# Two masked convolutions on eight cores: five upper copies in the middle stage for eleven, mask products spread out, channel 1 two chunks behind

**Profiler page.** How to read it: one execution, slowest core, us unless ns; L and a number is a source line. 1 busy time by engine, 2 the same in 40 slices (tenths; PEclk the granted TensorE clock), 3 DMA queues, 4 the chain that set the end, 5 groups by cost and what they waited for, 6 DMA issues and landing times.

```text
span 394.4 us, 6408 instructions; the slowest of 8 cores (389.1 to 394.4 us)
## 1 busy us (share of the span) xinstructions
PE 360.7 (91%) x2267; PEld 241.7 (61%) x2267; DVE 284.1 (72%) x527; ACT 212.0 (54%) x288; POOL 145.0 (37%) x328
## 2 busy tenths in 40 slices
PE   8999999999998999938986918999997999999995
PEld 3997656888776666513443414555564677875694
DVE  3668465546799799926984254969779999997872
ACT  1114857747256167746789264177565455555542
POOL 1766687634665553940300000210401323232223
PEclk9999999969999899986999776999999999999999
DMA  7999999999961969998999732099983343333433
GB/s 166 318 322 329 328 331 333 331 323 333 338 215 39 252 127 215 214 258 218 243 284 272 162 126 106 2 238 247 249 213 136 139 168 145 147 131 136 167 135 109
DMA packets 16960, 84.24 MB, mean 214 GB/s; under 512 B 2208, under 2 KB 4896, under 8 KB 16160
## 3 DMA queue, kind: packets, MB, share of 16 engines
q1 hardware_dynamic: 16416, 67.06, 54.4%
q10 hardware_dynamic: 512, 16.77, 18.3%
HBM read 66.00 MB, written 34.59 MB: 255 GB/s over the span
## 4 chain that ended last, share of the span: by engine, by line
PE 61%; DVE 18%; DMA 14%; ACT 4%; issue 2%; POOL 0%; POOLq 0%; ACTq 0%; DVEq 0%
PE psum L1435 31%; PE psum L1499 22%; DMA big<-xs 14%; DVE store L1287 4%; PE psum L1520 3%; DVE bn L1013 3%; ACT store L966 2%; DVE store L1221 2%; PE psum L1369 2%; DVE big L1289 1%; DVE store L1265 1%; PE psum L1543 1%; DVE store L1166 1%; PE psum L1428 1%; PE psum L1367 1%
## 5 line engine op out<-in xcount | busy, mean ns | idle before, releaser
L1499 PE MATMUL psum<-store,wparts 128*128 128x448 f16 (+39 forms) x795 | 85.6, 256 | 3.4 <-DVE big L1282 3.3
L1499 PEld LDWEIGHTS psum<-store,wparts 128*128 128x128 f16 x795 | 58.1, 97 | 24.2 <-issue 4.3
L1319 PE MATMUL psum<-store,wparts 128*128 128x472 f16 (+10 forms) x264 | 54.5, 360 | 12.7 <-DVE edge_parts L1192 7.7
L847 ACT ACTIVATE store<-psum 128x320 f32<-128x320 f32 (+10 forms) x38 | 16.8, 442 | 75.7 <-PE psum L1435 74.5
L1021 DVE TENSOR_TENSOR store<-psum,store 128x640 f32<-128x640 f32 (+10 forms) x38 | 31.9, 839 | 33.0 <-ACT store L847 32.8
L1221 DVE SCALAR_TENSOR_TENSOR store<-store,sc,big 128x128 f32<-128x128 f32 (+13 forms) x27 | 31.6, 1191 | 30.6 <-DMA big<-xs 30.4
L1435 PE MATMUL psum<-store,bands 128*128 128x320 f32 (+36 forms) x174 | 50.5, 418 | 0.0
L1435 PE MATMUL psum<-store,edge_parts 128*128 128x320 f32 (+36 forms) x174 | 49.9, 413 | 0.3 <-PE psum L1369 0.3
L858 ACT ACTIVATE junk<-big,sc 128x2047 bf16<-128x2047 f32 (+1 forms) x26 | 49.5, 1902 | 0.4
L1319 PEld LDWEIGHTS psum<-store,wparts 128*128 128x128 f16 x264 | 26.7, 102 | 37.3 <-issue 19.9
L1013 DVE BATCH_NORM_STATS2 bn<-store 128x6 f32<-128x512 f32 (+4 forms) x88 | 44.7, 565 | 2.6 <-DMA store<-xl 2.4
(11 more groups left out here) (230 smaller groups left out, 541.2 us busy)
## 6 DMA issues: line engine op xcount, KB each, us to landing
out_u<-xu ACTq DMA_DIRECT2D x16, 1023.5 KB, 12.6
big<-xu SPq DMA_DIRECT2D x15, 1023.5 KB, 26.5
store<-xl SPq DMA_DIRECT2D x2, 1032.0 KB, 17.9
store<-xl SPq DMA_DIRECT2D x2, 968.0 KB, 27.9
store<-xl SPq DMA_DIRECT2D x2, 904.0 KB, 30.4
out_l<-big SPq DMA_DIRECT2D x2, 896.0 KB, 6.9
store<-xl SPq DMA_DIRECT2D x2, 840.0 KB, 28.3
big<-xs SPq DMA_DIRECT2D x2, 832.0 KB, 16.4
```

The lines of the kernel that those rows point to most:

```text
L1319: ins = T.matmul(out[:, t:t + cnt, o:o + width], wt, src[:, :, p0:p0 + width], start=b not in seen, stop=last_of[b] == n)
L1499: ins = T.matmul(out[r][:, t:t + cnt, k0:], wt, src[:, :, k0:], start=r not in started, stop=last_of[r] == j)
```

**Starting point.**

| | us |
|---|---|
| time, median of 3 runs (lowest to highest) | 397.37 (396.64 to 397.67) |
| the profiled execution: its own time | 396.3 |
| the profiled execution: span of its slowest core | 394.4 |
| spans of the eight cores | 389.1 to 394.4 |
| mean granted TensorE clock of the cores | 0.950 to 0.967 |

**Reference program.**

```python
def _L0_conv_ref(x, weight):
    causal_mask = jnp.tril(jnp.ones((H, W), dtype=bool))        # H = W = 2048
    xm = jnp.where(causal_mask, x, 0)
    y = conv_general_dilated(xm, weight[:, None], strides (1, 1),
                             padding=((5, R - 1 - 5), (5, S - 1 - 5)), feature_group_count=16)   # R, S = 6, 11
    return jnp.where(causal_mask, y, 0)
# _L1_conv_ref: the same with its own weight

def _gn(v, G=8, eps=1e-5):
    g = v.reshape(1, G, C // G, H, W)                            # C = 16
    m, s = mean and var of g over (2, 3, 4)
    return ((g - m) / sqrt(s + eps)).reshape(v.shape)

x = x + _L0_conv_ref(_gn(x), L0_weight)
x = x + _L1_conv_ref(_gn(x), L1_weight)
```

**Modification.** The list `UPS_SUMMED` loses two uppers, which VectorE then counts; the orders of loads, counts, reads and of `PLAN0` are written anew; channel 1's early chunks come two places behind channel 0's; one copy of an upper follows every ninth square, where it followed every third, so that 2 + 3 of the 16 copies are issued in the middle stage, where it was 2 + 9; the 32 small mask products are issued one ahead of each of as many large products from part 18 on, where several stood ahead of each large product of part 20; the hook comes after part 30 instead of inside part 31; the mask's load and the sums of two weight bands come a little later.

```diff
@@ -37,7 +37,8 @@
 
 F = (2, 3)
 F_MIN = min(F)
-EARLY = [(ch, q) for q in reversed(range(F_MIN, NQ)) for ch in range(CPG) if q >= F[ch]]
+LAG = 2
+EARLY = [(ch, q + ch * LAG) for q in reversed(range(F_MIN - LAG, NQ)) for ch in range(CPG) if F[ch] <= q + ch * LAG < NQ]
 NE = len(EARLY)
 LATE = [(ch, 0) for ch in range(CPG)] + [(ch, q) for ch in range(CPG) for q in range(1, F[ch])]
 NP0 = len(LATE)
@@ -48,7 +49,7 @@
 NUP = CPG * UP_PIECES
 NBIG = 5
 UP_LAST = 2
-UPS_SUMMED = (0, 1, 2, 3, 4, 5, 6, 7, 8, 9, 10, 13)
+UPS_SUMMED = (0, 1, 2, 4, 5, 7, 8, 10, 12, 13)
 UP_SHARED = 14
 UP_HALF = 2 * BNS
 UP_SHARE = 3 * BNS
@@ -101,10 +102,10 @@
 
 
 
-LOADS = "xxxxxxxxxxxxyxuxxyxuxuxuxyuxuxuxyuxuxuxyxxuuuuuu"
-COUNTS = "xxxxxxoxoxoxxoxxooyoxoxxoyoxoxoxoxoyoxoxooxoyoxmoxooxoyoxoxououoshaob"
-ACT_READS = "ooooooooUoooUoUoUooUoUooUooUoUooUooooUooUoUo"
-POOL_READS = "ddddddddddddmdmmdmdmmmdmmdmmdmmmdmmdmdmdmdmdmdmdmd"
+LOADS = "xxxxxxxxxxxyxxuxxyuxxuuuxxyuuxxuyxxuuxxyuuuxxuuu"
+COUNTS = "xxxxxxoxxooxoxxoyoxxooxxoyoxxoouoxxooyouoxxoyoxmoxouoxoxoyouooxoxsohab"
+ACT_READS = "ooooooooUooUooUoUoooUooUoooUooooUooUooUoUo"
+POOL_READS = "dddddddddddmmddmmdmdmmmmmdmdmmmdmdmdmdmdmdmdmdmddm"
 
 
 def decode(letters, **items):
@@ -131,8 +132,8 @@
 
 
 FIRST_PARTS = ACT_READS.count("o")
-HOOK_PART, HOOK_AFTER = 31, 3
-MASKS_PART, MASKS_AT = 20, 1
+HOOK_PART = 30
+MASKS_PART, MASKS_LAST = 18, 19
 
 COUNTED = [item for item in FIRST[:-UP_LAST] if item[0] == LOW or item[1] not in UPS_SUMMED]
 ALL_PARTS = [("out", n) for n in range(NEP)]
@@ -246,7 +247,7 @@
 
 UNITS = [("part", n) for n in range(NEP)]
 UNITS.insert(HOOK_PART + 1, ("stats0",))
-UNITS.insert(MASKS_PART + 1, ("masks",))
+UNITS.insert(MASKS_PART, ("masks",))
 UNITS += [("step0", s) for s in range(NS0)] + [("step1", n) for n in range(len(PARTS1))]
 
 
@@ -316,10 +317,10 @@
 
 
 PLAN0 = """
-    rWrsppfppprpfhgfwffpgfrxglhgplyrppgpufrpvhpplpgrpffopppAggfffgigoBhifkffkcYgpoggfipzlgffpppkhfggfolpgiZfkfodgggpffipkggfgogfiggfogkik
+    WrspphfhprflrwpflgpprppfupfgphfpgrppfflxfpggppvgrpfgyrhgppoAoipffggicflfkfkgzfofBpigfgfkYfhgoggdipfpgZfgkglpggfoipffgppkgogiffggkgoik
     """.replace(" ", "").replace("\n", "")
 
-UPPERS_FIRST, UPPERS_EACH = 2, 3
+UPPERS_FIRST, UPPERS_EACH = 2, 9
 
 
 def order0():
@@ -664,7 +665,6 @@
         @block.sync
         def _(sp):
             sp.dma_start(px, cst[:, 0:PX]).then_inc(s_px, 16)
-            sp.dma_start(c16[:, 0:MASK16], cst16[:, 0:MASK16]).then_inc(s_cst16, 16)
 
             def load_low(cq):
                 ch, q = cq
@@ -686,6 +686,8 @@
             for n, (what, which) in enumerate(FIRST):
                 if n == 1:
                     sp.dma_start(bands_all[:, 0:BANDS1_AT], w_bands[0]).then_inc(s_bands0, 16)
+                if n == 6:
+                    sp.dma_start(c16[:, 0:MASK16], cst16[:, 0:MASK16]).then_inc(s_cst16, 16)
                 if n == 7:
                     sp.dma_start(c32[:, :], cst[:, PX:]).then_inc(s_cst, 16)
                     sp.dma_start(bands_all[:, BANDS1_AT:2 * BANDS1_AT], w_bands[1]).then_inc(s_bands1, 16)
@@ -986,10 +988,6 @@
             V.tensor_scalar(SHIFT_ZEROS, SH_AG[:, 0:1], X_ZEROS / P / N_GROUP, None, ALU.mult)
             V.tensor_scalar(SHIFT_SQUARES, SH_AG[:, 0:1], SH_AG[:, 0:1], -X_ZEROS / P / N_GROUP, ALU.mult, ALU.mult)
             V.tensor_scalar(NEG_SHIFT, SH_AG[:, 0:1], -1.0, None, ALU.mult).then_inc(s_shift, 1)
-            dve.wait_ge(s_bands0, 16)
-            for ch in range(CPG):
-                V.tensor_tensor(wsum0[:, ch], bands[:, 0, ch, 0], bands[:, 0, ch, 1], ALU.add).then_inc(s_wsum0, 1)
-
             def tap_sums():
                 dve.wait_ge(s_cst, 16)
                 V.tensor_reduce(WMAX, taps, AX.X, ALU.max, apply_absolute_value=True)
@@ -1039,6 +1037,10 @@
                 link(V.tensor_scalar(SUMS[:, 3:4], SUMS[:, 3:4], EPS / P, None, ALU.add))
 
             for n_done, (what, which) in enumerate(DVE_FIRST):
+                if n_done == 1:
+                    dve.wait_ge(s_bands0, 16)
+                    for ch in range(CPG):
+                        V.tensor_tensor(wsum0[:, ch], bands[:, 0, ch, 0], bands[:, 0, ch, 1], ALU.add).then_inc(s_wsum0, 1)
                 if n_done == 12:
                     tap_sums()
                 if what == "out":
@@ -1369,16 +1371,6 @@
                 ins = T.matmul(psum[:, (PSUM_BANKS - 1) * BANK:], zeros[:, 0:P], zeros, start=True, stop=True)
             ins.then_inc(s_ps_zero, 1)
 
-            def mask_conv():
-                v = small_ps("masks", CPG * MC_COLS)
-                for ch in range(CPG):
-                    groups = [(0, [(0, 1, di, MT_OWN0 + 16 * di, 16) for di in range(2)] + [(0, 0, di, MT_NEXT0 + 8 * di, 8) for di in range(2)]),
-                              (MC_OUT1, [(1, 1, di, MT_OWN1 + 10 * di, 10) for di in range(2)] + [(1, 0, di, MT_PREV1 + 10 * di, 10) for di in range(2)])]
-                    for at, terms in groups:
-                        for layer, dj, di, m, n in terms:
-                            yield partial(T.matmul, v[:, ch * MC_COLS + at:ch * MC_COLS + at + n], bands[:, layer, ch, di, dj], mtaps[:, m:m + n],
-                                           start=(dj, di) == (1, 0), stop=(dj, di) == (0, 1))
-
             def part_plan(n):
                 k, t0, t1 = EPARTS[n]
                 ch, q = EARLY[k]
@@ -1401,6 +1393,18 @@
                 return [partial(T.matmul, out[r][:, t:t + cnt, k0:], wt, src, start=first_of[r] == j, stop=last_of[r] == j)
                         for j, (r, t, cnt, wt, src, k0) in enumerate(plan)]
 
+            def mask_conv():
+                v = small_ps("masks", CPG * MC_COLS)
+                for ch in range(CPG):
+                    groups = [(0, [(0, 1, di, MT_OWN0 + 16 * di, 16) for di in range(2)] + [(0, 0, di, MT_NEXT0 + 8 * di, 8) for di in range(2)]),
+                              (MC_OUT1, [(1, 1, di, MT_OWN1 + 10 * di, 10) for di in range(2)] + [(1, 0, di, MT_PREV1 + 10 * di, 10) for di in range(2)])]
+                    for at, terms in groups:
+                        for layer, dj, di, m, n in terms:
+                            yield partial(T.matmul, v[:, ch * MC_COLS + at:ch * MC_COLS + at + n], bands[:, layer, ch, di, dj], mtaps[:, m:m + n],
+                                           start=(dj, di) == (1, 0), stop=(dj, di) == (0, 1))
+
+            mask_terms = list(mask_conv())
+
             def part_ready(n):
                 k, t0, _ = EPARTS[n]
                 ch, q = EARLY[k]
@@ -1420,20 +1424,20 @@
                 if n == MASKS_PART:
                     pe.wait_ge(s_cst, 16)
                     pe.wait_ge(s_bands1, 16)
-                    terms = list(mask_conv())
-                per = -(-len(terms) // (len(matmuls) - MASKS_AT))
+                if n >= MASKS_PART:
+                    terms = mask_terms[:len(matmuls)]
+                    del mask_terms[:len(matmuls)]
                 for j, matmul in enumerate(matmuls):
-                    if j >= MASKS_AT:
-                        for term in terms[(j - MASKS_AT) * per:(j - MASKS_AT + 1) * per]:
-                            ins = term()
-                            if term is terms[-1]:
-                                ins.then_inc(s_mmc, 1)
-                    if n == HOOK_PART and j == HOOK_AFTER:
-                        pe.wait_ge(s_ones, 1)
-                        pe.wait_ge(s_sums0, 1)
-                        T.matmul(small_ps("stats0", 4), ones[:, :], SUMS, start=True, stop=True).then_inc(s_tot0, 1)
+                    if j < len(terms):
+                        ins = terms[j]()
+                        if n == MASKS_LAST and j == len(terms) - 1:
+                            ins.then_inc(s_mmc, 1)
                     ins = matmul()
                 ins.then_inc(s_emm, 1)
+                if n == HOOK_PART:
+                    pe.wait_ge(s_ones, 1)
+                    pe.wait_ge(s_sums0, 1)
+                    T.matmul(small_ps("stats0", 4), ones[:, :], SUMS, start=True, stop=True).then_inc(s_tot0, 1)
 
             def step0(s):
                 ch, q = STEPS0[s]
@@ -1523,6 +1527,7 @@
             for u in UNITS:
                 if u[0] == "part":
                     part(u[1])
+                    assert u[1] < MASKS_LAST or not mask_terms
                 elif u[0] == "step0":
                     step0(u[1])
                 elif u[0] == "step1" and u[1] < AHEAD:
```

**Outcome.** Change in run time: +1.1%.

| | before | after |
|---|---|---|
| time, median (lowest to highest), us | 397.25 (396.64 to 397.67) | 401.53 (400.37 to 402.5) |
| ratio, with its 95% interval | | 1.0108 (1.0069 to 1.0146) |
| span of the slowest core, us | 394.4 | 398.5 |
| spans of the eight cores, us | 389.1 to 394.4 | 391.8 to 398.5 |

The change makes the kernel 1.1% slower, 4.3 us, where 386 us were forecast.

A forecast was written before the change was run, and what follows sets the result against it. The middle stage was taken to be bound by DMA; 397.4 - 11 (TensorE idle) - 2 (work at the lower clock) - 1 (mask products) + 2.5 (late stores) = about 386 us, range 377 to 395 us.

The forecast's parts named there:

- That the middle stage is bound by DMA, and that fewer copies shorten it.: Middle stage, bound by DMA: six fewer upper copies give back 11 us of TensorE idle time and 2 us of clock.
- 27 us fit there, and I charge 2.5 us for stores that come late.: Last stage: six moved copies (27 us) fit at 320 to 350 us, DMA 0.36 busy; late stores cost 2.5 us.
- Spread out they should keep the clock; I credit 1 us.: Mask products, in a stretch with granted clock 0.89 worth about 3.3 us: spreading them keeps the clock; 1 us credited.
- The lag of channel 1 moves work and loads without removing any; nothing credited.: Channel 1's early chunks two places behind channel 0's: work and loads move, none is removed; nothing credited.
- The strongest way to the other side: Middle held by VectorE's order gains nothing; late stores and copies hold back last-stage output buffers: 400 us; slower overall 0.08.

**Why the prediction was wrong.**

**The main cause.** The six copies of upper pieces (`out_u<-xu`) taken out of the middle stage bought about 25 us there and cost about 19 us in the last stage, where they hold up the stores of `out_l`; the rest of the change, called the new orders here, cost about 6 us in the mean of the cores; and with the copies moved the slowest core lies further behind the others. With the copies alone moved in the old kernel, the second totals (the matmul with which the last stage begins) came at 218.7 us in place of 243.5 us and the last stage took 168.2 us in place of 149.1 us (means of eight cores, one chip): ratio 0.9915. The whole change on the same chip had 1.0099. Over all the runs compared there the mean span of the cores was 392.5 us before, 387.3 us with the copies alone moved and 393.6 us with the whole change; the slowest core took 394.7, 391.4 and 398.9 us. So the whole change lost 4.2 us, 1.1 us in the mean core and 3.1 us by the cores drifting apart.

**That the middle stage is bound by DMA, and that fewer copies shorten it.** Right, and sized too low. 13 us were credited, half of TensorE's idle time and some clock. Measured were 24.8 us with the copies alone moved, nearly the full 27 us of DMA time that the six copies take. VectorE's wait for the shifted images `xs` fell from 30.4 to 11.0 us with the whole change, and TensorE's granted clock rose from 0.66, 0.88 and 0.76 in three stretches to 1.00, 0.91 and 1.00.

**"27 us fit there, and I charge 2.5 us for stores that come late."** This is the step that failed, on what the six moved copies cost in the last stage; the term was 19 to 20 us. It laid the copies into the stretch where DMA was 0.36 busy, from 320 to 350 us. But they are issued by the program one at each step from the first on, and so they fall together with the stores of the largest chunks. Even before, DMA was 0.90 and 0.96 busy from 260 to 300 us, while five copies went out, which the slices of the page before show too (27 to 30); that burst ended with no wait for an output buffer on that core. With eleven, DMA is 0.94 busy for 100 us, two stores took 27.6 and 20.6 us to land, ScalarE waited 20.7 us for the buffers they held, and TensorE idled 18.5 of those 100 us. Nor was it idle time alone: over the whole last stage of that core TensorE idled 15.9 us more than before, and its busy time grew by 6.8 us for the same products, at a granted clock of 0.93 in place of 0.99. With the six copies left out of the changed kernel, the last stage was 151.5 us long and DMA 0.59 busy. With all of them made, but one at every second step, it was 157.6 us and the kernel 2.8% faster than before (0.9719, 0.9679 to 0.9759): about two thirds of the cost was how they were laid, close together and beside the stores of the largest chunks.

The copies and the stores run on two queues. The Trainium skill says in "DMA: Bandwidth & Descriptors", section "Queues, rings and completion order", that each DMA engine takes turns between the queues that have work, packet by packet. This case's trace agrees as far as it goes: in the 27.6 us of the longest store the packets of the stores' queue filled 52.0% of the sixteen engines' time and those of the copies' queue 47.9%, and on the slowest core the longest landing of a store went from 15.0 to 27.6 us. By that rule, putting stores on a queue of their own does not shield them.

**"Spread out they should keep the clock; I credit 1 us."** This was said of the small mask products. The clock's fall was real on the core that was read, 0.77 from 75 to 90 us, with the hook (where TensorE takes the totals of the first statistics) at 128.4 us; but on the seven other cores of the same run it was 1.00 in that stretch, and their hooks lie between 123.7 and 124.9 us. In a second trace of the kernel before all eight cores had 1.00 there and none a late hook. So there was next to nothing to win; a stretch of one core was taken for a property of the kernel.

**"The lag of channel 1 moves work and loads without removing any; nothing credited."** It and the rewritten orders were not free. With eleven copies in the middle again, the changed kernel was 0.9% slower than the old (1.0090, 1.0063 to 1.0117). The hook came 2.0 us later and the last product of the early chunks 5.1 us later than in the old kernel, in the mean of eight cores on one chip. TensorE's idle time from 100 us to that product grew from 1.6 to 5.0 us, and on the core that was read it waited there for VectorE, which now counts two more uppers, and adds the sums of the early chunks in another order. About 0.8 us more is an estimate of what the granted clock took: from 124 us to that product it stood below 1.00 for some microseconds on four of the eight cores (0.50 from 127 to 130 us on one), where all had 1.00 before. Some 0.9 us of the 5.1 us are not accounted for. Which of the parts of the rewriting does it (the two uppers, the lag, the place of the hook) was not tried.

**The strongest way to the other side** was named by half: late stores that hold back output buffers under a last stage that TensorE fills is what happened, down to the time, 400 us. That the time fits is luck: it was tied to a middle stage that gains nothing, which was false, and the 25 us gained there were lost again by larger costs than any that it named. All slower outcomes together had been given 0.08.

**What stays open.** With the six copies moved the cores drift apart: in the trace of the whole change on the chip of those runs the last stages ran from 163.3 to 176.9 us, where those of the kernel before lay within 0.4 us; in its first trace they ran from 168.0 to 173.2 us. The traces show an order in this that no run explains: in all five traces with eleven copies in the last stage (the whole change twice, the copies alone twice, the copies at every second step), of the cores 0 and 1, 2 and 3, 4 and 5, 6 and 7 the even one had the longer last stage, twenty pairs of twenty. Nor was it tried what the old orders would give with the copies laid at every second step.

**What to carry to other kernels.**

Work moved off a full resource must be laid against the resource's load at the times at which the program will issue it, not against the emptiest stretch or the mean of the stage: here one changed line, issuing at every second step, turned a loss of 1% into a gain of 2.8%, each against the kernel before on the same chip. Where a change has one part that relieves and several that reorder, time the relieving part alone first; here it was a gain of 0.9 to 1.4% that the rest hid. And look at all cores before a dip of one is priced: the slowest core's trace can hold an event that no other core had.

**What the runs showed of the hardware.**

- A burst of nearly full DMA cost little while no output buffer was waited for: at 0.90 and 0.96 busy over 40 us TensorE was busy 20.00 and 17.85 of 20 us; at 0.94 over 100 us, with such waits, it idled 18.5 us.
- Under a full DMA the cores of one program drift apart. The last stage differs by 0.6 and 0.4 us between the eight cores in the two traces of the kernel before, by 5.2 and 13.6 us in the two traces of the whole change, and by 2.6 us with the six copies left out (149.7 to 152.3 us).
- In the whole change the queue of stores and loads took more of the engines' time for the same bytes: 67.06 MB at 56.5% of a span of 398.5 us, which is 225 us, against 54.4% of 394.4 us, 215 us, before.
